# A transformer pair on one core: layer 1's projections and their turning chain on an earlier schedule

**Trace summary.** The page is one execution under the profiler, slowest core; times in us unless marked ns, Lnnn a source line. Parts: engine busy times, 40 slices in busy tenths (PEclk is TensorE's granted clock), DMA queues, the critical chain, the costliest instruction groups (busy, mean ns, idle before and its releaser), DMA issues.

```text
span 599.5 us, 11218 instructions
## 1 busy us (share of the span) xinstructions
PE 518.8 (87%) x3562; PEld 212.9 (36%) x3610; DVE 474.3 (79%) x1601; ACT 395.0 (66%) x909; POOL 242.2 (40%) x425
## 2 busy tenths in 40 slices
PE   3437899999999989999699889999699899999985
PEld 2213333333334443333234443433233344333334
DVE  6969989889897988789498887788498887989215
ACT  1301687686867688687377688678476777686861
POOL 8136962222121462895113164597303152222134
PEclk9759999999999999999799999999899999999996
DMA  6351221101010100322220200312311110200001
GB/s 205 106 168 35 65 85 47 51 2 52 4 49 3 50 1 21 87 61 80 65 81 2 80 2 15 102 38 82 107 42 41 41 58 20 80 4 1 2 1 37
DMA packets 17547, 31.06 MB, mean 52 GB/s; under 512 B 2224, under 2 KB 13008, under 8 KB 15504
## 3 DMA queue, kind: packets, MB, share of 16 engines
q1 hardware_dynamic: 16512, 29.07, 16.4%
q10 hardware_dynamic: 976, 1.27, 0.7%
HBM read 19.45 MB, written 7.34 MB: 45 GB/s over the span
## 4 chain that ended last, share of the span: by engine, by line
PE 54%; DVE 16%; ACT 10%; POOL 7%; issue 6%; DMA 4%; SPq 3%; ACTq 0%; DVEq 0%; POOLq 0%
PE bank L1087 17%; PE six_banks L1134 15%; PE six_banks L1142 13%; DVE top_lo L946 7%; ACT probs L719 6%; PE bank L1008 2%; DMA qg<-top_partsT 2%; PE bank L1002 2%; PE bank L1049 2%; POOL rot L344 2%; DMA scratch_q<-qk_parts 1%; DMA kg<-scratch_k 1%; DVE masked L941 1%; POOL rot L354 1%; ACT top_partsT L686 1%
## 5 line engine op out<-in xcount | busy, mean ns | idle before, releaser
L719 ACT ACTIVATE probs<-six_banks 128x512 f32<-128x512 f32 (+2 forms) x720 | 308.0, 489 | 130.0 <-PE six_banks L1134 109.3
L1142 PE MATMUL six_banks<-kg,qg 125*128 125x512 bf16 (+3 forms) x768 | 245.6, 334 | 41.2 <-DMA kg<-scratch_k 18.1
L1134 PE MATMUL six_banks<-qg,kg 128*128 128x512 bf16 (+3 forms) x720 | 222.7, 328 | 5.6 <-ACT probs L719 1.9
L946 DVE TENSOR_REDUCE top_lo<-six_banks 128x1 f32<-128x512 f32 x256 | 160.7, 683 | 42.9 <-PE six_banks L1142 41.7
L591 POOL TENSOR_SCALAR_AFFINE_SELECT probs<-probs 128x512 f32<-128x512 f32 x128 | 81.4, 636 | 250.3 <-ACT probs L719 233.6
L1087 PE MATMUL bank<-probs,vg 128*32 128x512 f32 (+3 forms) x1536 | 165.5, 497 | 0.8 <-issue 0.8
L1134 PEld LDWEIGHTS six_banks<-qg,kg 128*128 128x128 bf16 x768 | 73.0, 98 | 196.7 <-ACT probs L719 125.9
L941 DVE CUSTOM_DVE_ANT_0 masked<-six_banks,causal,top_lo 128x512 bf16<-128x512 f32 (+3 forms) x256 | 126.7, 546 | 15.1 <-PE six_banks L1142 13.9
L941 DVE CUSTOM_DVE_ANT_0 masked<-six_banks,causal 128x512 bf16<-128x512 f32 (+3 forms) x256 | 110.9, 487 | 30.4 <-PE six_banks L1142 30.4
L1142 PEld LDWEIGHTS six_banks<-kg,qg 125*128 125x128 bf16 x768 | 75.5, 99 | 81.0 <-issue 22.2
L1087 PEld LDWEIGHTS bank<-probs,vg 128*32 128x32 f32 x1536 | 32.1, 108 | 42.0 <-issue 31.4
(11 more groups left out here) (102 smaller groups left out, 384.8 us busy)
## 6 DMA issues: line engine op xcount, KB each, us to landing
qg<-scratch_q SPq DMA_DIRECT2D x48, 192.0 KB
kg<-scratch_k SPq DMA_DIRECT2D x24, 192.0 KB
scratch_k<-qk_parts SPq DMA_DIRECT2D x8, 384.0 KB, 2.6
scratch_q<-qk_parts SPq DMA_DIRECT2D x8, 384.0 KB, 2.6
rot<-rot SPq DMA_DIRECT2D x24, 128.0 KB, 2.3
turn<-in_tables SPq DMA_DIRECT2D x2, 1024.0 KB, 9.7
qg<-top_partsT SPq DMA_DIRECT2D x128, 3.0 KB
x_sb<-in_x SPq DMA_DIRECT2D x4, 256.0 KB, 7.1
```

What stands on the lines that cost most here:

```text
L719: nc.scalar.activation(probs[u % P_RING][:, j, 0:width(t)], bank[score_bank(e)[0]][:, 0:width(t)], ACT.Exp, scale=SCALE).then_inc(exp_done, 1)
L946: nc.vector.tensor_reduce(dst[:, T, j:j + 1], bank[MAX_BANK + m % M_RING][:, 0:w], AX.X, ALU.max).then_inc(max_done, 1)
L1134: nc.tensor.matmul(bank[sbank][:, 0:w], kg[k][:, jk, P * kt:P * (kt + 1)], qg[k][:, j, q0:q0 + w], start=True, stop=True).then_inc(scores, 1)
L1142: nc.tensor.matmul(bank[MAX_BANK + m % M_RING][:, 0:mw], qg[k1][0:MAX_ROW, j, P * T:P * (T + 1)], kg[k1][0:MAX_ROW, jk, key:key + mw], sta ...
```

**Timings so far.**

| | before |
|---|---|
| median of 3 runs | 603.97 us (602.8 to 605.67) |
| the profiled execution's own time | 601.25 us |
| its span | 599.5 us |
| granted TensorE clock, mean | 0.961 |
| TensorE matmul busy | 518.8 us (87%) |
| VectorE busy | 474.3 us (79%) |
| ScalarE busy | 395.0 us (66%) |
| GpSimd busy | 242.2 us (40%) |
| chain that ended last | PE 54%, DVE 16%, ACT 10%, POOL 7%, issue 6%, DMA 4%, SPq 3% |

**Reference program.**

```python
x = x + attn_a(layernorm(x))     # grouped heads, rotary, causal softmax, out @ Wo + bo
x = x + ffn(layernorm(x))        # x @ int4(kernel) + bias + (x @ a) @ b
x = x + attn_b(layernorm(x))     # 16 heads, rotary with its own tables, causal softmax
x = x + ffn(layernorm(x))        # the same weights

def attn(x):
    q, k = rope(x @ Wq + bq), rope(x @ Wk + bk)
    v = x @ Wv + bv
    s = where(causal, q @ k.T / sqrt(8), -inf)
    return softmax(s) @ v @ Wo + bo
```

**Change tried.** In slots 4 and 8 the first chunk keeps its norm transpose, keys and queries at offsets 12, 14 and 16, and its values go from 17 to 21. The second chunk's norm transpose, keys and queries go from 18, 19 and 21 to 17, 18 and 19; its values stay at 23. For all chunks of the step schedule, the first part, the rest, the second part and the last part come one step sooner after the projection, and the spill two steps sooner. The last tuple of `place_side` holds the offsets of norm transpose, keys, queries and values.

```diff
@@ place_side
 for _b in range(BATCH):
     _first, _second = PER_BATCH * _b + 1, PER_BATCH * _b
-    place_side(GPB * (_b + 1), 0, 1, _first, (0, 2, 6, 7), (12, 14, 16, 17))
-    place_side(GPB * (_b + 1), 0, 1, _second, (4, 5, 9, 11), (18, 19, 21, 23))
+    place_side(GPB * (_b + 1), 0, 1, _first, (0, 2, 6, 7), (12, 14, 16, 21))
+    place_side(GPB * (_b + 1), 0, 1, _second, (4, 5, 9, 11), (17, 18, 19, 23))
@@ sync
-                    for ago, action in ((2, swap), (11, spill)):
+                    for ago, action in ((2, swap), (9, spill)):
@@ gpsimd
-                for ago, action in ((4, times_table), (5, sum_of_turn), (8, rest_of_part0), (10, rest_of_part1)):
+                for ago, action in ((4, times_table), (5, sum_of_turn), (7, rest_of_part0), (9, rest_of_part1)):
@@ scalar
-                for ago, action in ((7, round_part0), (9, round_part1)):
+                for ago, action in ((6, round_part0), (8, round_part1)):
```

**Effect.** The kernel now needs 0.78% less time.

| | before | after |
|---|---|---|
| median of 5 runs each, side by side | 603.97 us (601.79 to 605.69) | 599.5 us (596.79 to 600.63) |
| ratio | | 0.9922 (95% interval 0.9902 to 0.9942) |
| span of the profiled execution | 599.5 us | 595.6 us |
| chain that ended last | (above) | PE 58%, DVE 15%, ACT 9%, POOL 7%, issue 5%, DMA 3%, SPq 1% |

The change makes the kernel 4.5 us faster. The engines' busy times hardly moved (GpSimd 242.2 to 242.6 us). In the chain that ended last the share of SPq fell by two points and that of DMA by one, and TensorE's own share rose by four.

The account below looks back on a forecast made before the run. All engines run in step, held up twice per batch by the chain through GpSimd's rest and the late last spill with its loads and row maxima. 604.0 - 11.2 + 8.4 = 601.2 us; predicted 601, range 595 to 606.

Parts of the forecast that it names:

- The stalls come from the late last spill and the loads behind it, and would go.: Starts of slots 7 and 11: last spill moves from offset 32 to 28, loads issue ahead of row maxima, both waits go.
- They are worth their waits, -11.2 us.: Starts of slots 7 and 11: removing TensorE's waits, 11.8 us idle in three, saves about 11.2 us.
- GpSimd's packed step 23 costs +4.2 us a batch, +8.4.: Step 23: GpSimd gets 6.1 us ahead of the last mask instead of 2.52; ScalarE waits; +4.2 us a batch, +8.4 in all.
- The rival, 7.5 us a batch lost on GpSimd and 608 us: Late masks and roundings: GpSimd's backlog holds TensorE and ScalarE in turn, 7.5 us a batch, 608 us; slower given 0.18.
- The net of -2.8 us: Whole kernel: -11.2 us of waits and +8.4 us of GpSimd load take 604.0 to 601.2 us.
- The values' move costs nothing.: First chunk's values, offset 17 to 21: VectorE work between like steps, no cost.

Follow-up runs that it names:

- the shorter chain alone: Kernel before with only the last three edits: roundings, rests and spill one, one and two steps sooner, offsets as before; 603.67 us against 603.25, ratio 1.0016.

**Why the prediction was right in its mechanism, and too cautious in one term.**

I had forecast 601 us, from 604.0 less 11.2 us of stalls plus 8.4 us of new load; the kernel took 599.5 us, 0.9922 of before (0.9902 to 0.9942).

The main cause of the gain: the last rotated and split piece of each batch is written and spilled about four steps sooner, so the next layer's loads are in flight while TensorE still has work, and the stalls at the starts of slots 7 and 11 are gone. Between the same causal masks on GpSimd in the two traces, which serve as fixed points, those starts take 7.19 and 6.71 us less, 13.9 us together. Against this stands a loss of 8.7 us in slots 5, 6, 9 and 10, where GpSimd's work now stands closer.

- *The stalls come from the late last spill and the loads behind it, and would go.* Right. With the table products on GpSimd cut from 512 to 32 columns and nothing moved, TensorE still waited 10.0 us for the row maxima in all, so the spill was late by its place in the schedule and not by a busy GpSimd. With the change the spill was issued 9.3 us sooner against slot 6's last mask, about the four steps that I had counted. With the row maxima of the kernel before sent from another queue in single issues, the last of them still took 6.05 us beside the loads and the kernel stayed at 0.9987 of before: the late loads hold them, and not merely the order in one queue, which is worth little (the waits fell from 11.8 to 8.6 us). The Trainium skill, "DMA: Bandwidth & Descriptors", section "Issuing engines are not separate DMA queues", says that transfers from several engines share the same DMA engines; the 6.05 us agree with it. With all four issues together the stalls did vanish, but slots 6 and 10 took 4.57 and 3.92 us longer, and in that time the loads landed; since the stalls come back when the issues are spread, I take this for the reason.
- *They are worth their waits, -11.2 us.* This is the term that was mis-sized: 13.9 us. I took TensorE's idle time alone. After 5.85 idle us its granted clock stood at the lower level of 1.2 GHz for another 3 us (0.51 in the stretch), and then rose to 2.4 GHz: matmuls of 512 columns started 0.43 us apart instead of 0.22, and eight of them lose some 1.5 us. Twice 1.5 is about the missing 2.7 us. With the offsets alone TensorE still waited 0.99 and 1.32 us, 9.0 us less than before, its clock stayed at 1.00, and the two starts gained 11.5 us, again 2.5 more than the idle time. The Trainium skill, "TensorE: Matmul & The Clock Gate", section "Part 1: The HAM clock gate (the "warmup" mystery)", has a clock that an idle array loses and work restores; the 0.72 in the idle stretch, 0.51 behind it and 1.00 later agree. No run here moves the clock by itself.
- *GpSimd's packed step 23 costs +4.2 us a batch, +8.4.* Right in sum, partly by luck: 3.63 and 5.09, 8.7 us. In slot 5 it ran much as forecast: 6 us of work between two masks, and ScalarE waiting for the sums behind it. But this execution was late by 1.9 us before that; without them the last mask came at 262.8 where I had said 263.8, and the second queries' sum ended at 265.7 where I had said 266.8, so this batch lost less than the 4.2 us. The other batch lost more. With the table products cut to 32 columns in both kernels the change still lost 4.5 us, 1.03 in slots 5 and 6 and 3.45 in slots 9 and 10. There GpSimd waited 2.29 us for the exchange of the second queries' halves, whose second piece landed 6.24 us after its issue behind the loads of group 11, which the earlier schedule now runs into. I had not counted that wait; with the full products it shows as 0.84 us. How much of the remaining 4.5 us is GpSimd's sums and subtractions stays open.
- *The rival, 7.5 us a batch lost on GpSimd and 608 us*, didn't come: the losses stayed at 3.6 and 5.1.
- *The net of -2.8 us* came out as -5.2 between the two traces and -4.5 between the medians, nearly all of the difference from the gain's term.
- *The values' move costs nothing.* Not tried by itself; it went along with the offsets.

The two halves of the change don't add. With the offsets alone the kernel took 600.64 us against 603.25 (0.9977, 0.9949 to 1.0004), with the shorter chain alone 603.67 (1.0016, 1.0001 to 1.0031). The shorter chain alone took 5.1 us of idle time from TensorE and won only 3.2 at the starts of slots 7 and 11, and it paid 4.4 us in slots 5, 6, 9 and 10. Half a stall still brought on the slow clock, and at slot 7 for 6 us of work where the full stall had been followed by 3. The offsets alone paid 8.6 us and won 11.5; on top of them the shorter chain takes away the last 2.3 us of waiting at almost no further loss (8.7 us).

**What to carry to other kernels.**

Price a stall of the leading engine by the time between two fixed points around it, not by its idle time: the work behind it may run at the half clock, and a stall that is only shortened may give back little. When a chain of small operations is moved up, write down for each step what its engine then has to do ahead of the one thing that others wait for; here such a sum gave 4.2 us a batch where 3.6 and 5.1 were lost. And look at which small transfers share the DMA engines with the bulk loads that the earlier schedule now runs beside.

**What the runs showed of the hardware.**

- After a wait of 5.85 us TensorE ran some 3 us at the half clock; after one of 3.22 us it ran 6 us so (granted clock 0.50 from 296.3 to 302.3). The longer wait was not followed by the longer slow stretch: the clock was low for some 6.8 us both times, and with the long wait more than half of this was over before work began.
- After a wait of 2.97 us the clock was still full when work began again (1.00 from 437.6 to 438.8) and fell only then, for some 3.4 us.
- A DMA issue costs ScalarE 0.7 to 0.8 us, four in a row 3.06 us, and the slot lost 4.57: more than the block itself. Set one by one between exponentials the same four cost the slots 0.7 and 0.6 us.
- A transfer of 3 KB issued on a queue of its own took 6.05 us while another queue moved 1.2 MB. One of 128 KB behind six loads in the same queue took 6.24 us, and 2.33 us where it stood clear of them.
